# Four of six weight tiles fetched behind the rows' loads, and the second experts' buffers prepared in the attention

**Profiler page.** One profiled execution on the slowest core, in us unless ns is written; L12 is line 12 of the kernel. 1 busy time (PEld: TensorE's weight loads), 2 busy tenths in 40 slices (PEclk: granted clock), 3 DMA queues, 4 the chain that ended last, 5 costly groups with the idle time before them and its releaser, 6 DMA issues.

```text
span 1205.0 us, 18377 instructions
## 1 busy us (share of the span) xinstructions
PE 1067.0 (89%) x6234; PEld 623.8 (52%) x6234; DVE 837.6 (70%) x2177; ACT 569.2 (47%) x1188; POOL 270.5 (22%) x266
## 2 busy tenths in 40 slices
PE   2988864799889989998999899997999898999997
PEld 1555552566344445665556346664564443564565
DVE  4677975566797886776668987774757887564374
ACT  1336430354457544454566334454675344555532
POOL 2343314000400031225000560315004105002310
PEclk8899975799999999999899989999999898999999
DMA  4134403334100031555332142645331001445120
GB/s 122 40 106 151 146 17 110 100 109 115 41 3 1 18 101 58 148 160 154 96 82 65 34 131 71 174 136 162 94 102 47 23 1 53 136 127 138 51 69 28
DMA packets 96212, 106.07 MB, mean 88 GB/s; under 512 B 12400, under 2 KB 74744, under 8 KB 96120
## 3 DMA queue, kind: packets, MB, share of 16 engines
q1 hardware_dynamic: 89464, 92.18, 26.2%
q0 software_dynamic: 6144, 12.60, 3.5%
q10 hardware_dynamic: 512, 0.13, 0.1%
HBM read 84.29 MB, written 26.22 MB: 92 GB/s over the span
## 4 chain that ended last, share of the span: by engine, by line
PE 58%; DVE 17%; issue 11%; POOL 7%; ACT 3%; DMA 3%; SPq 0%; POOLq 0%; DVEq 0%; ACTq 0%
PE ps L769 8%; PE ps L798 8%; PE ps L809 7%; PE ps L716 7%; PE ps L785 6%; PE ps L727 5%; PE ps L661 4%; POOL y L1446 4%; DVE mpart L1338 4%; PE ps L753 3%; POOL xs_rows L1430 3%; PE ps L671 2%; DVE rden L1367 2%; PE ps L736 1%; DVE xt L1098 1%
## 5 line engine op out<-in xcount | busy, mean ns | idle before, releaser
L1338 DVE TENSOR_REDUCE mpart<-ps 128x1 f32<-128x512 f32 x512 | 346.3, 687 | 136.5 <-PE ps L769 132.9
L987 ACT ACTIVATE prob<-ps 128x512 f32<-128x512 f32 x512 | 286.7, 595 | 242.6 <-PE ps L785 240.8
L769 PE MATMUL ps<-kT,qT 96*128 96x512 f32 x512 | 246.3, 486 | 22.7 <-DVE mpart L1338 21.8
L785 PE MATMUL ps<-qT,kT 97*128 97x512 f32 x512 | 197.8, 441 | 1.6 <-DMA qT<-mrow 1.6
L769 PEld LDWEIGHTS ps<-kT,qT 96*128 96x128 f32 x512 | 100.1, 196 | 184.6 <-DVE mpart L1338 128.0
L1446 POOL DMA_INDIRECT y<-ys_rows,slot x96 | 92.6, 964 | 284.1 <-DMA ys_rows<-ys 148.4
L798 PE MATMUL ps<-prob,val 128*32 128x512 f32 x1024 | 140.5, 622 | 7.7 <-ACT prob L987 7.6
L809 PE MATMUL ps<-prob,twos 128*32 128x512 f32 x1024 | 137.8, 610 | 0.0
L1430 POOL DMA_INDIRECT xs_rows<-xt,slot x96 | 93.8, 977 | 196.1 <-DVE slot L1249 141.1
L716 PEld LDWEIGHTS ps<-xsT,w 128*128 128x128 f32 x828 | 111.4, 197 | 21.9 <-issue 13.7
L716 PE MATMUL ps<-xsT,w 128*128 128x128 f32 x828 | 115.6, 283 | 2.5 <-DMA w<-packed 1.0
(11 more groups left out here) (182 smaller groups left out, 1294.9 us busy)
## 6 DMA issues: line engine op xcount, KB each, us to landing
w<-packed SPq DMA_DIRECT2D x69, 384.0 KB, 3.9
w<-packed SPq DMA_DIRECT2D x69, 321.0 KB, 3.4
xs<-xs_rows SPq DMA_DIRECT2D x30, 256.0 KB, 4.1
ys_rows<-ys SPq DMA_DIRECT2D x30, 256.0 KB, 4.5
x_seq<-in_xT SPq DMA_DIRECT2D x4, 512.0 KB, 4.2
w<-in_up SPq DMA_DIRECT2D x16, 128.0 KB, 2.6
w<-in_gate_up SPq DMA_DIRECT2D x16, 128.0 KB, 2.8
w<-in_down SPq DMA_DIRECT2D x16, 128.0 KB, 3.2
```

The lines of the kernel that those rows point to most:

```text
L769: pe.matmul(ps[:, to], qT[0:3 * HD, (b * GCS + m // MU) % NQS, j, t % TPC * P:(t % TPC + 1) * P], kT[0:3 * HD, b % 2, g, chunk(c)], start= ...
L785: pe.matmul(ps[:, to], kT[:, b % 2, group_and_chunk(gc)[0], t * P:(t + 1) * P], qT[:, (b * GCS + gc) % NQS, j], start=True, stop=True).the ...
L987: act.activation(prob[n % NP][:, j], ps[:, bank["score", n * G + j]], ACT.Exp, scale=SCALE)\
L1338: vec.tensor_reduce(mpart[:, g, j, t, c:c + 1], ps[:, bank["max", b, m]], AX.X, ALU.max)\
```

**Timings so far.**

| | us |
|---|---|
| median of 3 runs (1205.05 to 1209.44) | 1205.08 |
| profiled execution, own time | 1206.91 |
| profiled execution, span | 1205.0 |
| TensorE matmul busy | 1067.0 (89%) |
| VectorE busy | 837.6 (70%) |
| ScalarE busy | 569.2 (47%) |
| GpSimd busy | 270.5 (22%) |
| queue of SyncE, share of 16 DMA engines | 26.2% |
| weight tile of 384 KB, issue to landing, median | 3.9 |
| rows of `load_xs`, 256 KB, issue to landing, median | 4.1 |

**Task.**

```python
# x: (4, 1024, 128), float32; four sequences
x = layernorm(x + mingru2(x))        # two gated recurrent layers
x = layernorm(x + moe0(x))           # 8 experts, top 2: (silu(x @ w1[e].T) * (x @ w3[e].T)) @ w2[e].T
x = layernorm(x + gated_attn(x))     # 8 heads of 32, 2 key heads, rotary, 1024 x 1024 softmax
x = layernorm(x + moe1(x))           # 8 experts, top 2: relu(x @ w1[e] + b1[e]) @ w2[e] + b2[e]
```

**Change tried.** A set's first six fetches stood together, ahead of its scatters for the first layer and a little behind the first `load_xs` for the second. Now two of them (`EARLY`) stand in that place, for the second layer just ahead of the first `load_xs`, and the other four stand right behind the loads of the set's first rows. The two `zero` and four `pack` steps of the second layer move from the prologue to places 1 to 13 of the attention loop (in the queue of SyncE this is among the expert steps of set (0, 1)), and those of the first layer lie a little further apart. The first gather now waits for the second layer's `zero`, which reads `y`.

```diff
+EARLY = 2
 def first_fetches(i, b):
-    return [("fetch", i, b, m) for m in range(NW)]
+    return [("fetch", i, b, m) for m in range(EARLY)]

 def expert_steps(i, b):
-    out = [("load_xs", i, b, 0), ("load_xs", i, b, 1), ("turn_xs", i, b, 0)]
+    out = [[("load_xs", i, b, 0), ("load_xs", i, b, 1)] + [("fetch", i, b, m) for m in range(EARLY, NW)], ("turn_xs", i, b, 0)]
...
-          route2=(36.25, 38.75), scatter2=(37.85, 44.1), fetch2=(45.4, 46.7), experts2=(44.75, 56.75),
+          route2=(36.25, 38.75), scatter2=(37.85, 44.1), fetch2=(44, 44.6), experts2=(44.75, 56.75),
...
-FIRST = dict(banks=(-23, 0), row=(-1.85, -1.25), gru0=(-71.85, -65.65), ...
+FIRST = dict(banks=(-23, 0), fetch0=(-71.85, -65.65), fetch1=(-50.1, -45.1), row=(-1.85, -1.25), gru0=(-71.85, -65.65), ...
...
-             max1=(-10.65, -6.25), next=(-46.55, -38.95), pack=(-41.65, -4))
+             max1=(-10.65, -6.25), next=(-46.55, -38.95), pack0=(-41.65, -17),
+             pack1=(1, 13))
...
-    return out + spaced([("zero", i, n) for i in range(2) for n in range(2)]
-                        + [("pack", i, n) for i in range(2) for n in range(3 + i)], FIRST["pack"])
+    for i in range(2):
+        out += spaced([("zero", i, n) for n in range(2)] + [("pack", i, n) for n in range(3 + i)], FIRST[f"pack{i}"])
+    return out
...
                         g = gathers.index((i, b, n))
-                        if g:
+                        if g == 0:
+                            pool.wait_ge(s["zeroed1"], 32)
+                        else:
                             i0, b0, _ = gathers[g - 1]
```

More of the change, by code:

```diff
@@ L233 @@
               heads=(17.9, 24.5), ogate0=(35.75, 37.4), ogate1=(36.3, 39.05))
-FIRST = dict(banks=(-23, 0), row=(-1.85, -1.25), gru0=(-71.85, -65.65), norm0=(-61, -57.6), route0=(-58, -53.75),
+FIRST = dict(banks=(-23, 0), fetch0=(-71.85, -65.65), fetch1=(-50.1, -45.1), row=(-1.85, -1.25), gru0=(-71.85, -65.65), norm0=(-61, -57.6), route0=(-58, -53.75),
              dense0=(-56, -39.9), second0=(-39, -37.25), qkv0=(-36.45, -34.55), heads0=(-35.2, -31.2),
@@ L257, in prologue @@
                        ("logits", 0, 0, c)], on("norm"))
-        out += spaced(dense_fetches(0, 0, c, range(NW)), on("gru"))
+        out += spaced(dense_fetches(0, 0, c, range(NW)), on("fetch"))
         out += spaced(dense_route_steps(0, 0, c), on("route")) + spaced(dense_steps(0, 0, c), on("dense"))
```

**Predicted.** Scatters were taken to bound TensorE at the head of set (0, 1), TensorE itself the expert stage behind; 1205.1 - 2.4 - 1 + 0.5 = 1202.2 us, with part of the third tile's lateness 1202.5, range 1199 to 1207.

**Effect.** Slower: a run takes 0.63% more time than it did.

The changed kernel takes 1214.09 us (median of 7 runs, 1210.65 to 1218.71) against 1205.08 us for the kernel before beside it (7 runs, 1199.09 to 1210.97). The ratio is 1.0063, with a 95% interval of [1.0039, 1.0088]: slower by 0.6%, outside the forecast range of 1199 to 1207 us. Every ratio here is the one on record for kernels timed side by side. It is not the quotient of the two medians and differs from it by up to 0.15 points.

The account below looks back on a forecast made before the run.

Parts of the forecast that it names:

- Shorter pauses of the scatters: Heads of sets (0, 1) and (0, 2): two tiles in flight instead of six shorten the scatters' first pause by 2.4 us.
- Gained in full in layer 0's set of sequence 1: Head of set (0, 1): the shorter pause is idle time of TensorE, so all 2.4 us are gained.
- about 1 us in that of sequence 2: Set (0, 2): attention work covers part of the shorter pause, so 1 us is counted as gain.
- none in that of sequence 3: Set (0, 3): gathers are mixed in with the scatters, so no gain is counted.
- Third weight tile up to 1 us late: Four later tiles, issued behind the row loads while two tiles' matmuls run: the third may come up to 1 us late.
- rows of the second layer about 0.5 us of loss: Second layer's sets: two fetches ahead put the rows back about 2 us, against earlier weights; 0.5 us lost in all.
- Zeroing and packing fit into the expert stage: Stage at 230 to 300 us: DMA share 0.44 leaves room behind weights six tiles ahead; leaving the prologue gains nothing.
- The strongest way to the other side: Packing's small packets delay expert-stage transfers and second-layer rows come late three times: about 1209 us; no chance of its own.

**Why the prediction was wrong.**

The cause of the loss: the rewritten head of the expert stage's list is one unit shorter, and that moves TensorE's steps forward in its in-order queue. In layer 0's sets of sequences 2 and 3 the first transpose of the rows now stands ahead of the attention's out-projection. Its rows have not come, and it holds everything behind it. The shorter list alone, in the kernel before, makes it 1.0098 [1.0071, 1.0125] times as long; everything else of the change, with the list at its old length, makes it 0.9971 [0.9945, 0.9996] times as long. The whole measured 1.0063.

- **The step that failed: the forecast's sum has no term for the matmuls' places.** It counted fetches, scatters and packing and took every matmul to keep its place, without saying so. It left out that places are shares of a window by the length of the list. With the first transposes of the six sets alone put back to their old places, the changed kernel takes 0.9984 [0.9962, 1.0006] of the time before. With those alone moved forward, the kernel before takes 1.0055 [1.0034, 1.0076]. So this one step of each set carries most of the loss. Whether the rest, 0.1 to 0.4 points by these ratios, lies with the forward places of the other matmuls or with the second load of rows was not taken apart. The traces, compared by when the same VectorE instructions start, differ in where they lose: at the head of layer 0's set of sequence 3 the shorter list loses 8.2 us where the transposes alone lose 3.4, at that of sequence 2 it loses 2.8 where they lose 6.0, and it gives back 3.0 us between 912.6 and 960.0.
- **Shorter pauses of the scatters, 2.4 us each.** Right in mechanism, and in size against the one trace that it was read from: with two weight tiles fetched ahead in place of six, the first pause fell from 4.23 to 1.85 us and from 4.44 to 1.85 us. In sequence 2 three other kernels with six tiles ahead paused 3.04, 3.18 and 3.45 us, so the saving there is 1.2 to 2.6 us.
- **Gained in full in layer 0's set of sequence 1, about 1 us in that of sequence 2, none in that of sequence 3.** With the fetches alone moved, the trace shows 1.8, 3.1 and 0.0 us at these three. The second looks too small by 2 us: before, TensorE waited 1.70 us for rows there and had a granted clock of 0.94 over the 30 us around it, and with the fetches moved it did not wait and had 1.00. How much of this is the fetches' doing is open, for the trace with the packing alone moved gains 2.1 us at the same place. The kernel with the fetches alone moved took 1200.85 us, ratio 0.9939 [0.9907, 0.9972].
- **Third weight tile up to 1 us late, rows of the second layer about 0.5 us of loss.** The tiles cost nothing that shows, for TensorE waits for a weight tile 0.2 us in all with the fetches alone moved. For rows of the second layer it waits 1.0 us in each of the sets of sequences 0 and 1 there. In the changed kernel, where the transposes also stand earlier, these two waits are 3.48 and 3.00 us. The stretches of some 62 us around them show no loss in either kernel. In the changed one they are as long as before and 0.5 us shorter, at a granted clock of 0.94 for 0.94 and of 0.94 for 0.97.
- **Zeroing and packing fit into the expert stage.** Right within the noise: moved alone they gave a ratio of 1.0007 [0.9981, 1.0032], with TensorE busy 69.85 of 70 us at a DMA share of 0.59. The forecast had no wait of a matmul for a transfer in the prologue. There is one, 6.5 us for the first sequence at its very start, and it is 6.2 us after.
- **The strongest way to the other side,** packing that holds up the expert stage and second-layer rows that come late three times, had the right sign and about half the size (1209 us). The rows did come late twice, but the traces show no loss there, and the packing cost nothing that shows. The same transfers in the old order gave a gain.

With the list at its old length the same change took 1202.08 us, ratio 0.9971 where the forecast of 1202.5 us is 0.9978 of 1205.1. The terms for the transfers were thus right in sum. That they come so close is in part luck, as the term for the set of sequence 2 may be too small and the loss of 0.5 us did not show.

The wait costs more than its own length. In the changed kernel the transpose of layer 0's set of sequence 3 waits 3.77 us, from 725.81 to 729.57, and the granted clock over the 10.2 us from about its end is 0.70, where it was 1.00 before. The clock has two levels, 1.2 and 2.4 GHz, and windows of 1 us show 1.00 up to 728 and 0.50, the lower level, from 729 to 735. The 16 matmuls of the out-projection took 3.62 us for 1.95. From the last step ahead of the wait to the first expert matmul it is 11.3 us in place of 5.8. Over the 68.1 us around it (716.4 to 784.5 before) the loss is 8.0 us. In three other kernels that do not wait there and run at 1.00 it is at most 0.1 us. The Trainium skill, "TensorE: Matmul & The Clock Gate", section "HAM oscillation — how this bites in real kernels", describes this, a wait for a transfer that leaves the next burst of matmuls on the low clock; this trace agrees. The waits do not explain every low stretch: with the first transposes put back the clock was 0.98 over the same work without a wait before the transpose.

The steps behind the transpose did not pass it. Before, the out-projection started right behind the same step without a wait; after, no matmul started in the 3.77 us. The Trainium skill, "Perfetto Trace Analysis", section "Tensor Engine Instruction (MATMUL, LD_WEIGHTS)", says that TensorE's queue has limited reorder, in that it can pull weight loads ahead of matmuls in flight. The trace agrees as far as matmuls go: none was pulled ahead.

**What to carry to other kernels.**

Where a schedule is made from lists spread over windows, grouping two steps moves all steps behind them, on every engine. Compare the order of each engine's queue before and after an edit, and pad the list so that only the intended steps move. A step that waits for a transfer belongs in an in-order queue behind all work that is ready: here 0.2 of an attention step too early made over half of a loss of 0.98%, while the moved fetches bring 0.3 to 0.6%. And keep bulk transfers out of flight while a chain of small indirect transfers is on the critical path.

**What the hardware showed that was not expected.**

The pause after the seventh indirect transfer went all the way down, from 4.23 us with six weight tiles fetched ahead to 1.85 us with two, and that is the length of the pause with none in flight (1.85 us). The two tiles had in all likelihood landed by then: the window of the pause after, 195.82 to 197.67 us, has a DMA share of 0.10, as that of the later pause of before has (208.50 to 210.40), and the window of the long pause, 195.80 to 200.00, has 0.54. So what two tiles in flight during the pause would cost was not seen. With six ahead the pause is not always the same: over four traces it was 4.18 to 4.58 us in layer 0's set of sequence 1 and 3.04 to 4.44 us in that of sequence 2.

A short wait can be followed by the low clock, and need not be. Before, TensorE waited 1.70 us for rows in layer 0's set of sequence 2, at the end of 4.1 us in which it was busy 2.43, and then ran 11.4 us at 0.85. With the first transposes put back in the changed kernel it waited 1.44 us at the same place and ran the 11.4 us at 1.00. So the wait alone is not shown to be the cause. The windows, two of before and then the one with the transposes put back:

```profile
459.50:463.60 4.10, 2.43 (x12) 0.45 (x10) 3.33 (x12) 1.20 (x2) 1.04 (x1) 1.00 0.45 138
463.60:475.00 11.40, 10.88 (x62) 7.44 (x62) 6.88 (x17) 4.90 (x10) 0.00 (x0) 0.85 0.08 25
```

```profile
463.60:475.00 11.40, 10.63 (x71) 7.00 (x71) 7.21 (x17) 5.17 (x11) 0.00 (x0) 1.00 0.49 164
```

And executions of one kernel differ by more than the change is worth: the one with the list at its old length took 1193.93 us at a mean granted clock of 0.956 and 1206.68 us at 0.946. Sums of single traces are good to a few microseconds only; the ratios carry the verdicts.
